# Second attention of a two-layer network: another layout for the transposed q and k

## The chip, the cores and the metric

The kernel runs on one core of a Trainium2 chip. The metric is the device time of one execution in microseconds (us). The engines are named as the profile names them: PE is TensorE (PEld its weight loads), DVE is VectorE, ACT is ScalarE, POOL is GpSimd and SP the engine that issues most transfers.

## What is computed

Two layers, each an attention and a feed-forward network, with a residual and a layer norm behind each of the four. There are 2 sequences of 512 tokens with 512 features. Only the attention of the second layer is touched by the change. It is unusual: for each token it attends over the 32 heads of that same token, not over other tokens.

```python
# x: [2, 512, 512]; H = 32 heads of D = 16 features
q = (x @ wq.T + bq).reshape(B, S, 32, 16)
k = (x @ wk.T + bk).reshape(B, S, 32, 16)
v = (x @ wv.T + bv).reshape(B, S, 32, 16)
scores = einsum('bshd,bstd->bsht', q, k) / 4        # 32 x 32 for each token
probs = softmax(scores, axis=-1)
context = einsum('bsht,bstd->bshd', probs, v)
x = layernorm(x + context)
```

## The kernel before

The 1024 tokens are 8 tiles of 128 tokens. Each engine has its own program, written out by hand in a fixed order; semaphores join them. No scheduler moves anything.

For the second attention the order on each engine follows a loop over s = 0..7, in which several tiles are in flight at once:

- **PE** runs `project1(s)` (q, k and v of tile s, 36 products of 128 x 128 by 128 x 512, lines 423, 425 and 427), `scores1(s-1)` (line 657), four transposes of the layer-normed x of an older tile (line 560) and `context1(s-2)` (line 674). The scores of tile 7 come later, between two halves of the second chunk of the last feed-forward network.
- **DVE** adds the bias to q and k while it copies them out of PSUM into `qpad` and `kpad` (line 1225). In these a head takes 32 columns, of which the last 16 are zero. `turn_qk` then transposes both in blocks of 32 x 32 (lines 1233 and 1236), so that features come onto the partitions and tokens into the columns: partition 32g + e holds feature e of the tokens 32g to 32g + 31. Then come the steps of other tiles: row maxima and their subtraction (`softmax1`, lines 1250 and 1251), the transpose of the probabilities (line 1257), the division (lines 1266 and 1268), the transpose of the context (line 1275), and the residual and layer norm (lines 1105 to 1118). With s = 7 `turn_qk` goes ahead of `softmax1`.
- **ACT** builds the block-diagonal k (`k_blocks`, four copies, line 934) that lets one product compute the scores of four tokens, each with its own k; likewise v (`v_blocks`, line 947). It also copies v out of PSUM (line 957), takes the exponential (line 962) and rounds x (line 845).
- **POOL** adds the bias to v (line 387), computes the deviations (line 327) and prepares weights.

A score product takes from `qT` the 32 heads of column i as the stationary operand and from `kbd` the 4 x 32 columns of the same i as the moving one, and writes 32 rows of PSUM. Four products (j = 0 to 3) go to four different groups of 32 rows, and so side by side. There are 32 such products for a tile. The trace has two records, each with its weight load, for each product: 64 for a tile.

What waits for what, around the change: `turn_qk(t)` waits for `kpad` and for the scores of the tile before; `k_blocks(t)` for kT; `scores1(t)` for kbd, for qT and for the subtraction of the tile before; `v_blocks(t-1)` follows `k_blocks(t)` on ACT; `context1` waits for `v_blocks`; `softmax1(t)` waits for the scores of tile t.

Of the kernel before, what the change touches and what calls it, by code (L numbers as in the profile page):

```python
# [28 lines left out]
P = 128  # L29
# [7 lines left out]
H1, E1 = 32, 16  # L37
# [19 lines left out]
F32, F32R, BF16 = mybir.dt.float32, mybir.dt.float32r, mybir.dt.bfloat16  # L57
# [18 lines left out]
def build(nc, xT, x, wqkv, bqkv, wo, eye, eye16, units, unit_scale, b1, ffn1_scale, out):  # L76
    with ExitStack() as ctx:
        def sb(name, shape, dt=F32, at=ctx):
            return at.enter_context(nc.sbuf_tensor(name, shape, dt))

        def sem(name):
            return ctx.enter_context(nc.semaphore(name))
# [68 lines left out]
        with ExitStack() as s2:  # L151
            w_qkv1 = sb("w_qkv1", [P, 3, KC, 2, D], F32R, s2)
            bias1 = sb("bias1", [P, 3, D], F32, s2)
            qpad = sb("qpad", [P, H1, 32], F32, s2)
            kpad = sb("kpad", [P, H1, 32], F32, s2)
            qT = sb("qT", [P, 32, H1], F32, s2)
            kT = sb("kT", [P, 32, H1], F32, s2)
            kbd = sb("kbd", [P, 32, 4, H1], F32, s2)
            vs = sb("vs", [P, E1, H1], F32, s2)
            vT = sb("vT", [P, 2, 32, E1], F32, s2)  # L160
            vbd = sb("vbd", [P, 32, 4, E1 + 1], F32, s2)
            mx1 = sb("mx1", [P, 32], F32, s2)
            pr = sb("pr", [P, 32, 32], F32, s2)
            prT = sb("prT", [P, 32, 32], F32, s2)
            rec1 = sb("rec1", [P, 32], F32, s2)
            cn = sb("cn", [P, E1, 32], F32, s2)
            ctx1 = sb("ctx1", [P, H1, E1], F32, s2)
# [56 lines left out]
        dve_qT, dve_kT, dve_vT = sem("dve_qT"), sem("dve_kT"), sem("dve_vT")  # L224
# [195 lines left out]
        def _(pe):  # L420
# [226 lines left out]
            def scores1(t):  # L647
                pe.wait_ge(dve_qT, t + 1)
                pe.wait_ge(act_kbd, t + 1)
                if t == 0:  # L650
                    pe.wait_ge(dve_xl, TILES + 6)
                if t:
                    pe.wait_ge(dve_sub, t)
                for s in range(8):
                    for j in range(4):
                        i = 4 * s + j
                        mm = nc.tensor.matmul(bank[4 + s // 4][32 * j:32 * j + 32, (s % 4) * P:(s % 4 + 1) * P],
                                              qT[:, i, :], kbd[:, i, :, :], start=True, stop=True,
                                              skip_group_check=True)
                mm.then_inc(pe_S1, 1)  # L660

# [100 lines left out]
            for s in range(TILES):  # L762
                project1(s)
                if s == 0:
                    transpose_x(1, 6, 6)
                    transpose_x(1, 7, 7)
                if s >= 1:
                    scores1(s - 1)
                if s >= 3:
                    transpose_x(2, s - 3, 3)  # L770
                if s >= 2:
                    context1(s - 2)

            def feed_forward1(w_lo):
                gate_up(1, 0, w_lo)
                gate_up(1, 1, w_lo, lambda: scores1(7))
                context1(6)
                gate_up(1, 2, w_lo)
                context1(7)
                transpose_x(2, 5, 4)  # L780
                gate_up(1, 3, w_lo)
                transpose_x(2, 6, 5)
                transpose_x(2, 7, 6)
                for k in range(4, len(GU1)):
                    gate_up(1, k, w_lo)
                down(1, lambda t: None, w_lo)
# [8 lines left out]
        def _(act):  # L795
# [110 lines left out]
            for k in range(3, len(GU0)):  # L906

                i = (k - 4) // 2
# [16 lines left out]
            def k_blocks(t):  # L925

                act.wait_ge(dve_kT, t + 1)
                if t == 0:
                    act.wait_ge(pool_pads, 2)
                else:  # L930
                    act.wait_ge(pe_S1, t)
                for g in range(4):
                    rows = slice(32 * g, 32 * g + 32)
                    ins = nc.scalar.copy(kbd[rows, :, g, :], kT[rows])  # L934
                ins.then_inc(act_kbd, 1)

            def v_blocks(t):
# [26 lines left out]
            for s in range(TILES):  # L964
                evacuate_v(s)
                if s >= 3:
                    x_hi(2 * TILES + s - 3, 3)
                if s == 7:
                    k_blocks(s)
                if s >= 1:  # L970
                    exp1(s - 1)
                if s < 7:
                    k_blocks(s)
                if s >= 1:
                    v_blocks(s - 1)
# [16 lines left out]
        def _(dve):  # L992
# [199 lines left out]
            for k in range(3, len(GU0)):  # L1192
# [7 lines left out]
                i = (k - 6) // 2  # L1200
# [27 lines left out]
            def turn_qk(t):  # L1228

                dve.wait_ge(dve_ke, t + 1)  # L1230
                if t:
                    dve.wait_ge(pe_S1, t)
                nc.vector.transpose(qT[:].rearrange("p i h -> p h i"), qpad[:]).then_inc(dve_qT, 1)
                if t:
                    dve.wait_ge(act_kbd, t)
                nc.vector.transpose(kT[:].rearrange("p i h -> p h i"), kpad[:]).then_inc(dve_kT, 1)  # L1236

            def turn_v(t):
                dve.wait_ge(pool_ve, t + 1)
# [38 lines left out]
            for s in range(TILES):  # L1278
                evacuate1(s, 0)
                if s >= 3:  # L1280
                    normalise(2 * TILES + s - 3)
                if s >= 1:
                    turn_v(s - 1)
                evacuate1(s, 1)
                if s == 0:
                    x_lo(TILES + 6, 6)
                    x_lo(TILES + 7, 7)
                if s == 7:
                    turn_qk(s)
                if s >= 1:  # L1290
                    softmax1(s - 1)
                if s >= 3:
                    x_lo(2 * TILES + s - 3, 3)
                if s < 7:
                    turn_qk(s)
                if s >= 1:
                    turn_probs(s - 1)
                if s >= 2:
                    context_divide(s - 2)
                    if s < 7:  # L1300
                        context_residual(s - 2)
# [93 lines left out]
```

## Time and profile before

| | |
|---|---|
| median of 3 runs | 614.67 us (613.65 to 616.68) |
| span of the profiled execution | 612.2 us |
| instructions | 9289 |
| busy: PE | 562.4 us (92%) |
| busy: DVE | 349.1 us (57%) |
| busy: ACT | 231.7 us (38%) |
| busy: POOL | 311.2 us (51%) |
| second attention, from its first product to the feed-forward network's fourth chunk | 357.8 to 498.4 us of the span |

The times of the three runs are the only ones that stand beside the span; the profiled execution's own time on the device is not listed apart. The span is 2.5 us under the median, which takes in what lies around the first and the last instruction. Below, a shift of the work in the trace is put onto the median as it is.

The shares of the table are averages over stages that have different limits. For the change the stretch of the second attention alone counts, so the rows further down are of that stretch.

### The profile page before, as it was taken

Reading aid. Unit: us, or ns where it says so; the run is one execution under the profiler, and the core shown is the slowest. Engines: PE = TensorE matmul, PEld = TensorE weight load, DVE = VectorE, ACT = ScalarE, POOL = GpSimd, SP = SyncE. Lnnn points to the kernel's source line nnn. Section 1 sums busy time; section 2 is a strip of 40 time slices with the busy share of each in tenths; the row PEclk is TensorE's granted clock in tenths of the full one; section 3 lists DMA queues with packets and bytes.
Section 4 is the critical chain, followed back from the end, with each engine's and each line's share of the span. In section 5 each row is a group of like instructions: output and inputs, shape, how many; then the busy total and the mean of one; then the engine's idle time right before and its main releaser. Section 6 shows DMA issues by size and latency. Waiting matters only on the chain.

```text
span 612.2 us, 9289 instructions
## 1 busy us (share of the span) xinstructions
PE 562.4 (92%) x3700; PEld 431.5 (70%) x3700; DVE 349.1 (57%) x498; ACT 231.7 (38%) x372; POOL 311.2 (51%) x293
## 2 busy tenths in 40 slices
PE   8877999999999999999999998887886879999996
PEld 6543454688888888888888876666764658888884
DVE  2899636653544544210035686999998785444066
ACT  0855766331222212210000136867778833333000
POOL 7792001108895766765696652222222139877611
PEclk9987999999999999999999999899896989999999
DMA  9321000005445341111132300000000003322112
GB/s 278 110 87 35 2 2 2 0 2 185 142 147 179 103 147 43 51 52 52 46 100 62 99 23 18 1 19 19 20 18 20 19 4 101 94 79 70 52 51 86
DMA packets 22926, 40.10 MB, mean 66 GB/s; under 512 B 2145, under 2 KB 4577, under 8 KB 22881
## 3 DMA queue, kind: packets, MB, share of 16 engines
q1 hardware_dynamic: 18368, 30.44, 16.5%
q10 hardware_dynamic: 4512, 9.04, 4.4%
q8 instruction: 31, 0.51, 0.3%
q14 instruction: 15, 0.11, 0.1%
HBM read 37.38 MB, written 2.10 MB: 64 GB/s over the span
## 4 chain that ended last, share of the span: by engine, by line
PE 64%; issue 21%; POOL 7%; DVE 5%; DMA 1%; ACT 1%; SPq 0%; POOLq 0%; DVEq 0%
PE banks L423 19%; PE banks L425 18%; PE banks L427 14%; DVE smax L1039 4%; PE banks L516 3%; PE banks L501 2%; POOL vs L387 2%; POOL ring L414 2%; PE banks L475 2%; POOL ring L410 1%; POOL rstd L327 1%; PE banks L439 1%; PE banks L551 1%; PE banks L560 1%; DMA b_qkv<-bqkv 1%
## 5 line engine op out<-in xcount | busy, mean ns | idle before, releaser
L423 PE MATMUL banks<-xh,ring 128*128 128x512 f32 x400 | 159.1, 398 | 6.2 <-issue 3.1
L425 PE MATMUL banks<-xl,ring 128*128 128x512 f32 x400 | 157.8, 395 | 0.3 <-issue 0.3
L327 POOL TENSOR_TENSOR rstd<-mv,half 128x1 f32<-128x1 f32 x32 | 19.6, 612 | 174.8 <-DVE mv L1112 174.8
L414 POOL TENSOR_TENSOR ring<-raw,ring 128x512 fp32r<-128x512 f32 x75 | 100.5, 1340 | 5.9
L423 PEld LDWEIGHTS banks<-xh,ring 128*128 128x128 f32 x400 | 76.4, 191 | 23.6 <-issue 6.1
L425 PEld LDWEIGHTS banks<-xl,ring 128*128 128x128 f32 x400 | 76.4, 191 | 17.0 <-issue 1.3
L427 PE MATMUL banks<-xh,ring 128*128 128x512 f32 x224 | 87.2, 389 | 0.0
L410 POOL TENSOR_TENSOR ring<-raw,uscale 128x512 fp32r<-128x512 f32 x42 | 44.6, 1061 | 58.2 <-PE banks L427 56.5
L427 PE MATMUL banks<-ring,hid 128*128 128x512 f32 x184 | 72.8, 396 | 0.0
L423 PE MATMUL banks<-ring,hid 128*128 128x512 f32 x184 | 72.7, 395 | 0.0
L862 ACT CAST hid<-hf 128x512 fp32r<-128x512 f32 x46 | 28.6, 621 | 112.2 <-DVE hf L1136 71.1
L1136 DVE TENSOR_TENSOR hf<-banks,sg 128x512 f32<-128x512 f32 x28 | 19.4, 692 | 67.0 <-PE banks L427 50.6
L1148 DVE TENSOR_TENSOR hid<-hf,hid 128x512 fp32r<-128x512 f32 x46 | 40.2, 876 | 30.2 <-ACT hid L862 30.2
L412 POOL TENSOR_TENSOR raw<-raw,uscale 128x512 f32<-128x512 f32 x42 | 48.7, 1159 | 0.0
L427 PEld LDWEIGHTS banks<-xh,ring 128*128 128x128 f32 x224 | 42.0, 188 | 8.7
L845 ACT CAST xh<-banks 128x512 fp32r<-128x512 f32 x24 | 13.5, 597 | 90.8 <-PE banks L560 90.6
L410 POOL TENSOR_TENSOR ring<-raw,ones 128x512 fp32r<-128x512 f32 x33 | 36.5, 1107 | 18.6 <-PE banks L425 14.6
L1105 DVE TENSOR_TENSOR z<-banks,x_tok 128x512 f32<-128x512 f32 x16 | 11.0, 690 | 61.2 <-PE banks L427 54.8
L1039 DVE TENSOR_REDUCE smax<-banks 128x1 f32<-128x512 f32 x64 | 40.7, 686 | 4.7 <-PE banks L475 4.2
L934 ACT COPY kbd<-kT 32x1024 f32<-32x1024 f32 x32 | 33.5, 1047 | 24.1 <-DVE kT L1236 23.8
L427 PEld LDWEIGHTS banks<-ring,hid 128*128 128x128 f32 x184 | 34.5, 187 | 8.5
L423 PEld LDWEIGHTS banks<-ring,hid 128*128 128x128 f32 x184 | 34.5, 187 | 8.3
(134 smaller groups left out, 971.3 us busy)
## 6 DMA issues: line engine op xcount, KB each, us to landing
raw<-units SPq DMA_DIRECT2D x87, 256.0 KB, 2.6
scan<-units ACTq DMA_DIRECT2D x8, 1024.0 KB, 6.1
x_tok<-x SPq DMA_DIRECT2D x1, 2048.0 KB, 10.7
out<-x_tok SPq DMA_DIRECT2D x8, 256.0 KB, 2.0
xT<-xT SPq DMA_DIRECT2D x4, 256.0 KB, 5.2
xT<-xT SPq DMA_DIRECT2D x1, 1024.0 KB, 8.1
bias<-b SPq DMA_DIRECT2D x1, 768.0 KB, 5.2
w_qkv<-wqkv ACTq DMA_DIRECT2D x1, 384.0 KB, 3.1
```

The source lines that it names most:

```text
L327: nc.gpsimd.tensor_tensor(rstd[:, n % 2:n % 2 + 1], mv[:, n % 2, 1:2], half[:], ALU.pow)\
L410: ins = nc.gpsimd.tensor_tensor(hi, w, by, ALU.mult)
L412: ins = nc.gpsimd.tensor_tensor(w, w, by, ALU.mult)
L414: nc.gpsimd.tensor_tensor(lo, w, hi.bitcast(F32), ALU.subtract).then_inc(w_ready, 1)
L423: nc.tensor.matmul(psum, sh, mh, start=first, stop=False)
L425: mm = nc.tensor.matmul(psum, sh, ml, start=False, stop=last and sl is None)
L427: mm = nc.tensor.matmul(psum, sl, mh, start=False, stop=last)
L862: nc.scalar.copy(hid(layer, j)[:, 0, b * N:(b + 1) * N], hf[:, kk % 2, :]).then_inc(act_hh, 1)
L934: ins = nc.scalar.copy(kbd[rows, :, g, :], kT[rows])
L1039: nc.vector.tensor_reduce(smax[:, t, h:h + 1], bank[n % 2], AX.X, ALU.max, negate=True).then_inc(dve_max, 1)
L1136: tt(h, bank[3], sg[:, kk % 2, :], ALU.mult).then_inc(dve_h, 1)
L1148: tt(h[:, 1, b * N:(b + 1) * N], hf[:, kk % 2, :], h[:, 0, b * N:(b + 1) * N].bitcast(F32), ALU.subtract).then_inc(dve_hl, 1)
```

## The change

The tiles `qT`, `kT` and `kbd` have their last axes in another order. Before, column index i (one token of each group of 32) came first and the head last: the 32 heads of one token were 32 neighbouring fp32 values, and a DVE transpose wrote its blocks with a step of 128 bytes between values. Now the head comes first and i last: a transpose writes each block of 32 x 32 as it comes, in one piece, and a score product reads its 32 stationary and its 128 moving columns with a step of 128 bytes. The copies into `kbd` write 1024 values in one piece where they wrote 32 pieces of 128 bytes. No instruction is added, taken away or moved on any engine, and no wait changes.

```diff
-            qT = sb("qT", [P, 32, H1], F32, s2)
-            kT = sb("kT", [P, 32, H1], F32, s2)
-            kbd = sb("kbd", [P, 32, 4, H1], F32, s2)
+            qT = sb("qT", [P, H1, 32], F32, s2)
+            kT = sb("kT", [P, H1, 32], F32, s2)
+            kbd = sb("kbd", [P, 4, H1, 32], F32, s2)
...
                         mm = nc.tensor.matmul(bank[4 + s // 4][32 * j:32 * j + 32, (s % 4) * P:(s % 4 + 1) * P],
-                                              qT[:, i, :], kbd[:, i, :, :], start=True, stop=True,
+                                              qT[:, :, i], kbd[:, :, :, i], start=True, stop=True,
                                               skip_group_check=True)
...
-                    ins = nc.scalar.copy(kbd[rows, :, g, :], kT[rows])
+                    ins = nc.scalar.copy(kbd[rows, g], kT[rows])
...
-                nc.vector.transpose(qT[:].rearrange("p i h -> p h i"), qpad[:]).then_inc(dve_qT, 1)
+                nc.vector.transpose(qT[:], qpad[:]).then_inc(dve_qT, 1)
...
-                nc.vector.transpose(kT[:].rearrange("p i h -> p h i"), kpad[:]).then_inc(dve_kT, 1)
+                nc.vector.transpose(kT[:], kpad[:]).then_inc(dve_kT, 1)
```

## Rows read from the trace of the kernel before

**Rows 1.** Busy time by engine in two stretches; PEclk is the granted clock.

```profile
core 0: us, PE busy (x) PEld busy (x) DVE busy (x) ACT busy (x) POOL busy (x), PEclk, DMA share, GB/s
380.00:396.00 16.00, 12.38 (x162) 10.20 (x163) 13.07 (x15) 14.40 (x33) 3.16 (x3) 0.89 0.00 1
414.49:430.18 15.69, 12.36 (x168) 9.84 (x168) 15.33 (x20) 11.59 (x24) 4.56 (x4) 1.00 0.07 18
```

**Rows 2.** Timeline, DVE, one tile's turn: start, us, instruction, idle before.

```profile
414.49 1.20 DVE L1250 TENSOR_REDUCE mx<-banks 128x32 f32<-128x1024 f32 x1
...
417.46 2.08 DVE L1233 STREAM_TRANSPOSE qT<-qpad 128x1024 f32<-128x1024 f32 x1
419.39 2.05 DVE L1236 STREAM_TRANSPOSE kT<-kpad 128x1024 f32<-128x1024 f32 x1
421.27 1.21 DVE L1257 STREAM_TRANSPOSE prT<-pr 128x1024 f32<-128x1024 f32 x1
422.41 0.32 DVE L1266 RECIPROCAL rec<-banks 128x32 f32<-128x32 f32 x1
...
430.18 1.20 DVE L1250 TENSOR_REDUCE mx<-banks 128x32 f32<-128x1024 f32 x1
```

**Rows 3.** Timeline, ACT, the same turn.

```profile
421.47 4.23 ACT L934 COPY kbd<-kT 32x1024 f32<-32x1024 f32 x4 [3.43 <-DVE kT L1236]
425.73 4.99 ACT L947 COPY vbd<-vT 32x128 f32<-32x128 f32 x16
430.74 1.06 ACT L957 COPY vs<-banks 128x512 f32<-128x512 f32 x1
431.60 0.63 ACT L845 CAST xh<-banks 128x512 fp32r<-128x512 f32 x1
432.67 1.06 ACT L962 ACTIVATE pr<-pr 128x1024 f32<-128x1024 f32 x1 [0.44 <-DVE pr L1251]
```

**Rows 4.** Timeline, PE, two turns.

```profile
396.76 1.96 PE L657 MATMUL banks<-kbd,qT 128*32 128x128 f32 x64
...
400.32 0.50 PE L423 MATMUL banks<-w_qkv,xh 128*128 128x512 f32 x1
...
408.35 0.40 PE L425 MATMUL banks<-w_qkv,xh 128*128 128x512 f32 x1
408.58 0.40 PE L427 MATMUL banks<-w_qkv,xl 128*128 128x512 f32 x1
...
425.80 1.95 PE L657 MATMUL banks<-kbd,qT 128*32 128x128 f32 x64 [0.92 <-issue]
428.81 0.66 PE L560 MATMUL banks<-ident,x_tok 128*128 128x128 f32 x4 [1.06 <-DVE x_tok L1118]
430.82 1.98 PE L674 MATMUL banks<-vbd,prT 128*32 128x68 f32 x64 [1.35 <-issue]
```

**Rows 5.** Line 657 over the whole span: count, shortest, median and longest in ns.

```profile
L657 PEld LDWEIGHTS banks<-kbd,qT x512: 106/110/110, 367.8 to 477.0; 128*32 128x32 f32 x171
L657 PE MATMUL banks<-kbd,qT x512: 269/273/297, 367.8 to 477.1; 128*32 128x128 f32 x171
```

**Rows 6.** Timeline, PE and then DVE, the first turns.

```profile
367.80 1.95 PE L657 MATMUL banks<-kbd,qT 128*32 128x128 f32 x64 [1.38 <-issue]
380.56 1.95 PE L657 MATMUL banks<-kbd,qT 128*32 128x128 f32 x64 [2.22 <-issue]
385.57 1.18 PE L674 MATMUL banks<-vbd,prT 128*32 128x68 f32 x64 [3.06 <-issue]
...
369.81 1.23 DVE L1250 TENSOR_REDUCE mx<-banks 128x32 f32<-128x1024 f32 x1 [4.37 <-PE banks L657]
382.57 1.22 DVE L1250 TENSOR_REDUCE mx<-banks 128x32 f32<-128x1024 f32 x1 [3.26 <-PE banks L657]
398.78 1.23 DVE L1250 TENSOR_REDUCE mx<-banks 128x32 f32<-128x1024 f32 x1 [1.05 <-PE banks L657]
```

**Rows 7.** Timeline, PE and DVE, the last scores and what follows.

```profile
475.45 1.95 PE L657 MATMUL banks<-kbd,qT 128*32 128x128 f32 x64
...
477.47 1.23 DVE L1250 TENSOR_REDUCE mx<-banks 128x32 f32<-128x1024 f32 x1 [3.19 <-PE banks L657]
...
498.36 0.50 PE L423 MATMUL banks<-xh,ring 128*128 128x512 f32 x1 [1.40 <-DVE xl L1088]
```

## The prediction, made before the changed kernel had run

> **What bounds the kernel now.** I read the busy time by stretch first, then one tile's turn on each engine in the timelines, then the start and the end of the stage. Over the span PE is busiest, but not in the second attention. In one steady turn of 15.69 us, from one row maximum to the next, DVE is busy 15.33 us and PE 12.36 [rows 1]; the small rest on DVE are gaps between instructions that no wait ends, for none of its rows there carries an idle time [rows 2]. PE idles in each turn for kbd or vbd (ACT) and for x_tok (DVE): 0.92, 1.06 and 1.35 us [rows 4]. ACT idles 3.43 us for kT and 0.44 for pr [rows 3]. So in the steady turns, which bring the maxima of tiles 3, 4 and 5, **DVE's own work is the bound**. In the first turns and at the end it isn't: there DVE waits 4.37, 3.26 and 1.05 us for the scores [rows 6], and 3.19 us for those of the last tile [rows 7]. In those places a chain is the bound: scores (PE), maximum, subtraction, the two transposes (DVE), four copies (ACT), scores of the next tile.
>
> **What the change takes away.** Both transposes write with a step of 128 bytes now and take 2.08 and 2.05 us. The transpose of the probabilities has the same size, reads and writes in one piece, and takes 1.21 us; the next instruction starts 1.14 us after it [rows 2]. The changed transposes are of that form, so I give them its price.
> - As a load on DVE: 1.93 + 1.88 us from start to start become 2 x 1.14, a gain of **1.53 us a turn**.
> - On the chain, from the start of the first to the end of the second: 1.93 + 2.05 = 3.98 becomes 1.14 + 1.21 = 2.35, a gain of **1.63 us**.
>
> The four copies into kbd take 4.23 us, 1.06 each for 1024 values; the exponential, in one piece on both sides, takes 1.06 for the same count [rows 3]. Pieces of 128 bytes cost nothing now, so writing in one piece gains nothing.
>
> **What it adds.** Call x the time by which the 64 score records of a tile (1.95 us [rows 4]) get longer. No row before shows PE reading with a wide step, neither as moving nor as stationary operand, so x is bounded.
> - From below: 0. The reads might keep their pace; nothing lets them get faster, as what is read now is already in one piece.
> - The nearest rows are those of other engines, and of writes: DVE 2.05 against 1.21 us (1.7 times), and on ACT the copy of v, which writes with a step of 128 bytes, 0.86 us from start to start, against 0.63 us of the cast of equal size, itself with the fixed part in it [rows 3]. Counted per value they are alike: 1.93 us / 1024 = 1.9 ns on DVE, 0.86 us / 512 = 1.7 ns on ACT. If PE too needs 1.7 ns for each moving value, a record of 128 columns takes 0.22 us; four run side by side, so 16 rounds take 3.5 us. The records start 1.95 - 0.27 = 1.68 us / 63 = 27 ns apart [rows 4, 5], 1.7 us in all; so x = 1.8 by that, and 1.2 to 1.4 by the ratio of 1.7 to 1.8.
> - From above: if a record reads its moving operand twice at that pace, 16 rounds take 7 us (x = 5.3); if the four groups of rows no longer run side by side, 64 x 107 ns = 6.8 us (x = 5.1).
>
> I take **x = 1.7**, a doubling, since it is what both engines show per value; 0 and 5.2 stay for the range. The weight load is also strided: a load takes 110 ns, of which four overlap, 27 ns each [rows 5]; doubled with the products it stays beside them, and I give it nothing of its own.
>
> [...]
>
> **The sum, in order of the stage.** Shifts against the trace before, negative is earlier.
> 1. First scores (367.80): kbd comes 1.63 earlier, but PE had waited only 1.38 [rows 6]: -1.38, and their end -1.38 + x.
> 2. Second scores wait for the chain: a further -1.63, so -3.0 + x at 380.56, and so the vbd behind kbd on ACT, the first context (385.57, 3.06 us of idle before it) and the projection behind that on PE. Third scores (396.76): -3.0 + x; their end, for which the maximum at 398.78 waits, **-3.0 + 2x**. DVE's wait of 1.05 us there is no limit, for what is before it comes earlier too.
> 3. Three turns bound by DVE, to the maxima of tiles 3, 4 and 5: 3 x -1.53 = -4.6, so -7.6 + 2x. This holds while PE's turn fits into 15.69 - 1.53 = **14.16 us**. PE's turn without idle: 396.76 to 400.32 (scores, transposes, context) 3.56, on to 408.58 8.26, and some 0.3 until what follows, 12.1 us [rows 4]. So x may be 2.0 before PE takes over; 1.7 leaves 0.3.
> 4. Once more the chain to kbd, -1.63: -9.3 + 2x. That carries vbd, the context of tile 5 and the first chunk of the feed-forward network, and with it the last scores (475.45), which wait for nothing [rows 7]. Their end: **-9.3 + 3x**.
> 5. The maximum at 477.47 waits for that end (3.19 us idle), DVE then works on to the last layer norms, and PE waits for it (1.40) at 498.36 [rows 7]. Behind that lies PE's own work to the end, which moves as a whole.
>
> With x = 1.7: -9.3 + 5.1 = **-4.2 us**. The span would be 608.0, the median 614.67 - 4.2 = **610.5**. What is late next: in the steady turns DVE still, with PE 0.3 us behind it. ACT needs 15.69 - 3.43 - 0.44 = 11.8 of 14.16 us and is no bound.
>
> Granted clock: in 380 to 396 its mean is 0.89, where in the steady turn it is 1.00 [rows 1]; PE had stood still for 2.22 and 3.06 us there [rows 6]. Shorter idle may give back part of that, longer reads may delay PE elsewhere where it has little spare: 1.5 us either way.
>
> **The rivals.**
> - **PE reads without a penalty** (x = 0): -9.3, 605.4 us. For it: nothing in the trace shows PE slowed by a step. Against it: all strided rows there are slower.
> - **PE becomes the bound and the kernel slower.** Place: the score products; it decides where x passes 2.0 in the steady turns, and the sum turns at about 2.4. Worked out for x = 5.1: the first context now waits for the second scores, +2.1 + 5.1 - 3.06 = +4.1 at the third scores; four turns of 12.1 + 5.1 = 17.2 against 29.04 + 2 x 15.69 = 60.4 us, +8.4; the idle behind the seventh scores (about 1.06 + 1.35) takes up 2.4 of the next 5.1, +2.7; the last scores +5.1. Sum **+20, 635 us**. For x = 3.4 (three times) the same steps give +0.7, +1.6, +1.0 and +3.4: +6.7, 621 us. [...] Against it: the records are fp32, of two parts each product, and may have room.
> - **The transposes don't get faster**, the cost being in fetching 32 pieces and not in writing: then only + 3x at the chain's three places, +5, 620 us. The transpose of prT speaks against it, which reads the same kind of tile.
>
> **How the numbers follow.** Little or no penalty (x under 0.8) 17%; about a doubling (0.8 to 2.4) 41%; more 40%, of it 28% near 5 and 12% between; transposes no faster 2%. A difference of 0.5% (3.1 us) is about what a measurement of this kernel can tell from no change. Faster by more: all of the first, three quarters of the second, 0.48. Within: the rest of the second and a little of the next, 0.15. Slower: 0.37. Cases of both signs hold most of the chance. The likeliest one's own range, for x from 1.2 to 2.2 with the clock, is 607 to 614. The range that should hold 8 in 10 reaches from x = 0 to x = 5.2: 605 to 635.
>
> **What would show it.** Lines 1233 and 1236 at 1.2 us each. Line 657: 64 records in 3.6 us, starting 54 ns apart. The steady turn 14.2 us, with DVE without waits; if PE is the bound, DVE's maxima wait for line 657 in every turn. Line 934 still 1.05. The last strided scores end 4 us earlier than before, and so does the end. I am wrong if the records start 27 ns apart, or 100, or if the weight load with its step becomes the pace instead of the product.

## The result, and the profile after

The changed kernel takes 624.74 us (median of 4 runs, 623.9 to 627.23) against 614.16 us before (median of 4 runs). The ratio is **1.0175, with a 95% interval of 1.0137 to 1.0213**: slower by some 10.6 us. Forecast was 610.5 us, faster by 4.2. The range of 605 to 635 us holds the time, the direction was wrong.

The profiled execution of the changed kernel took 627.23 us, its span 625.4 us. First the transposes, which are what the change is about on DVE. Count, shortest, median and longest in ns, over the whole span:

```profile
L1233 DVE STREAM_TRANSPOSE qT<-qpad x8: 1230/1235/1246, 361.1 to 468.9; 128x1024 f32<-128x1024 f32 x8
L1236 DVE STREAM_TRANSPOSE kT<-kpad x8: 1195/1202/1204, 362.3 to 470.1; 128x1024 f32<-128x1024 f32 x8
L934 ACT COPY kbd<-kT x32: 1042/1046/1055, 363.5 to 474.5; 32x1024 f32<-32x1024 f32 x32
```

They fell from 2.08 and 2.05 us [rows 2] to 1.24 and 1.20, and the copies into kbd kept their 1.05 us. The same view for the score products, to be held against [rows 5]:

```profile
L657 PEld LDWEIGHTS banks<-kbd,qT x512: 148/170/261, 368.1 to 488.6; 128*32 128x32 f32 x171
L657 PE MATMUL banks<-kbd,qT x512: 522/548/602, 368.1 to 489.0; 128*32 128x128 f32 x171
its engine sat idle before it (us, times) until:
  issue: 17.8, 92
who waited for it (us, times):
  DVE mx L1250: 30.3, 7
```

A record lasts 548 ns instead of 273, and DVE's row maxima wait 30.3 us in all for line 657, seven times of eight; in the kernel before it was 11.9 us in four waits. The timeline of PE in a steady turn and in the last one answers to [rows 4] and [rows 7]:

```profile
430.69 5.87 PE L657 MATMUL banks<-kbd,qT 128*32 128x128 f32 x64
436.49 0.66 PE L560 MATMUL banks<-ident,x_tok 128*128 128x128 f32 x4
437.08 1.16 PE L674 MATMUL banks<-vbd,prT 128*32 128x68 f32 x64
446.76 5.91 PE L657 MATMUL banks<-kbd,qT 128*32 128x128 f32 x64
...
483.65 5.88 PE L657 MATMUL banks<-kbd,qT 128*32 128x128 f32 x64
```

The 64 records take 5.87 us where they took 1.95. So **x is 3.92 us**, not 1.7. The turn is 446.76 - 430.69 = 16.07 us long and was 15.69, and the busy times in it show no idle time of PE (columns as in [rows 1]):

```profile
430.69:446.76 16.07, 16.07 (x169) 11.05 (x168) 14.29 (x19) 12.03 (x24) 4.83 (x4) 1.00 0.07 18
```

On DVE the waits stand where there were none in [rows 2]:

```profile
436.64 1.22 DVE L1250 TENSOR_REDUCE mx<-banks 128x32 f32<-128x1024 f32 x1 [1.48 <-PE banks L657]
...
452.75 1.22 DVE L1250 TENSOR_REDUCE mx<-banks 128x32 f32<-128x1024 f32 x1 [1.45 <-PE banks L657]
...
489.61 1.23 DVE L1250 TENSOR_REDUCE mx<-banks 128x32 f32<-128x1024 f32 x1 [9.48 <-PE banks L657]
```

DVE got what was promised and hands it on as waiting time; PE has become the bound. The stage reaches from its first projection to the product that starts at 498.36 in [rows 7]. Its first product before, and then its first product and the one that ends it after:

```profile
357.79 0.47 PE L423 MATMUL banks<-w_qkv,xh 128*128 128x512 f32 x1 [0.30 <-DVE qpad L1225]
```

```profile
359.54 0.47 PE L423 MATMUL banks<-w_qkv,xh 128*128 128x512 f32 x1 [0.32 <-DVE qpad L1225]
...
510.51 0.79 PE L423 MATMUL banks<-xh,ring 128*128 128x512 f32 x1 [1.40 <-DVE xl L1088]
```

It was 498.36 - 357.79 = 140.6 us long and is 510.51 - 359.54 = 151.0: +10.4 us, which is nearly all of the difference between the medians. The spans differ by 13.2 us; the other 2.8 lie ahead of the stage (1.75) and behind it (1.05), where both programs are the same. Differences of this size also appear between executions of one kernel: the spans of the four runs of the changed kernel reach from 622.1 to 625.4 us.

### The profile page after: what moved, and what is told of

It reads as the page before. It is cut to its first block, busy times and chain, and to the rows that moved or that the text cites. A ratio compares the mean times of both kernels' runs of the same rounds, so it can differ in the third digit from the quotient of the medians.

```text
span 625.4 us, 9289 instructions
## 1 busy us (share of the span) xinstructions
PE 591.7 (95%) x3700; PEld 441.6 (71%) x3700; DVE 338.2 (54%) x498; ACT 235.5 (38%) x372; POOL 313.1 (50%) x293
## 4 chain that ended last, share of the span: by engine, by line
PE 63%; issue 22%; POOL 7%; DVE 4%; ACT 2%; DMA 1%; SPq 0%; POOLq 0%; DVEq 0%
PE banks L423 19%; PE banks L425 18%; PE banks L427 14%; PE banks L516 3%; DVE smax L1039 3%; PE banks L501 2%; POOL vs L387 2%; POOL ring L414 2%; PE banks L439 2%; POOL ring L410 2%; POOL rstd L327 1%; PE banks L551 1%; PE banks L475 1%; PE banks L560 1%; DMA b_qkv<-bqkv 1%
## 5 line engine op out<-in xcount | busy, mean ns | idle before, releaser
L657 PE MATMUL banks<-kbd,qT 128*32 128x128 f32 x512 | 47.1, 552 | 0.6 <-issue 0.6
L947 ACT COPY vbd<-vT 32x128 f32<-32x128 f32 x128 | 41.8, 327 | 1.5
L427 PEld LDWEIGHTS banks<-ring,hid 128*128 128x128 f32 x184 | 34.5, 187 | 8.5
```

The costliest lines, as they stand in the source:

```text
L427: mm = nc.tensor.matmul(psum, sl, mh, start=False, stop=last)
L947: ins = nc.scalar.copy(to[:, :, g, j, 0:E1], vT[32 * g:32 * g + 32, t % 2].rearrange("p (s i) e -> p s i e", i=4)[:, :, j, :])
```

## The experiments

Open was why a score product takes three times as long, not twice. Theory **M**: fetching the moving columns sets the pace. Theory **W**: the strided weight load does. Then, for what makes M three and not two: the step in each stream, or the four streams that run side by side. "Block" means the 64 score records of one tile, and a "stream" the moving columns that one product reads.

The kernel before was run again beside the experiments. For the first four it took 615.7 us (median of 16 runs, 611.15 to 620.82), and their ratios stand against the same runs, without being exactly the quotient of the medians. Later it has one time beside each group, and so have the runs: such single times are too few for a verdict of some per cent, and what is concluded from them rests on the length of the block. In every trace all eight blocks lie within 0.1 us of the one shown.

### Which operand: only k, only q in the new layout

```diff
# against the kernel before: only k (the qT lines stay as before)
-            kT = sb("kT", [P, 32, H1], F32, s2)
-            kbd = sb("kbd", [P, 32, 4, H1], F32, s2)
+            kT = sb("kT", [P, H1, 32], F32, s2)
+            kbd = sb("kbd", [P, 4, H1, 32], F32, s2)
...
-                                              qT[:, i, :], kbd[:, i, :, :], start=True, stop=True,
+                                              qT[:, i, :], kbd[:, :, :, i], start=True, stop=True,
...
-                    ins = nc.scalar.copy(kbd[rows, :, g, :], kT[rows])
+                    ins = nc.scalar.copy(kbd[rows, g], kT[rows])
...
-                nc.vector.transpose(kT[:].rearrange("p i h -> p h i"), kpad[:]).then_inc(dve_kT, 1)
+                nc.vector.transpose(kT[:], kpad[:]).then_inc(dve_kT, 1)
```

> Only k in the new layout (kT, kbd), q as before: the 128 moving columns are 128 bytes apart, the 32 stationary ones lie in one piece. Theory M (the pace is set by fetching the moving columns): the 64 records of a tile take 5.9 us as in the changed kernel, PE bounds the turn at 16 us, and the time is near the changed kernel's, 624 to 626 us. Theory W (the pace is set by the weight load with its step): the block takes 1.95 us, kT 1.2 and qT 2.05 us, DVE and the chain gain 0.8 us a turn, 609 to 611 us. If the two reads add up on one path: something between, 3 to 5 us a block.

Measured: 624.97 us (median of 4 runs), ratio 1.0161 (1.011 to 1.0211). The timeline of PE, one block:

```profile
445.68 5.65 PE L657 MATMUL banks<-kbd,qT 128*32 128x128 f32 x64 [0.27 <-issue]
```

```diff
# against the kernel before: only q (the kT and kbd lines stay as before)
-            qT = sb("qT", [P, 32, H1], F32, s2)
+            qT = sb("qT", [P, H1, 32], F32, s2)
...
-                                              qT[:, i, :], kbd[:, i, :, :], start=True, stop=True,
+                                              qT[:, :, i], kbd[:, i, :, :], start=True, stop=True,
...
-                nc.vector.transpose(qT[:].rearrange("p i h -> p h i"), qpad[:]).then_inc(dve_qT, 1)
+                nc.vector.transpose(qT[:], qpad[:]).then_inc(dve_qT, 1)
```

> Only q in the new layout, k as before: the 32 stationary columns are 128 bytes apart, the moving ones in one piece. Theory M: block 1.95 us, qT 1.2 us, DVE and the chain gain 0.8 us a turn: first scores, second and third each 0.8 earlier, three turns of 0.77, 609 to 611 us. Theory W: block 5.9 us, 624 to 626 us. If the reads add up: between.

Measured: 610.56 us (median of 7 runs), ratio 0.9921 (0.9884 to 0.9958), faster by 0.8%. Its blocks and the record of the weight load:

```profile
437.47 2.02 PE L657 MATMUL banks<-kbd,qT 128*32 128x128 f32 x64
...
453.75 2.01 PE L657 MATMUL banks<-kbd,qT 128*32 128x128 f32 x64
```

```profile
L657 PEld LDWEIGHTS banks<-kbd,qT x512: 132/157/217, 366.7 to 473.4; 128*32 128x32 f32 x171
```

Theory W falls. A stationary operand with a step of 128 bytes lengthens the block by 0.07 us; the loads get longer (157 against 110 ns) but stay beside the products. With the moving operand alone the block takes 5.65 us, 3.70 of the 3.92 us of x; both operands together cost 0.15 us more than the two taken singly. And half of the change, the half on q, is a gain.

### How wide a step: groups of 2, 4, 8 and 16 tokens

Between "head last" and "token last" lie layouts in which groups of r tokens stand together. A transpose then writes runs of r values, and a product reads columns 4r bytes apart, q and k alike. With r = 2, against the kernel before:

```diff
-            qT = sb("qT", [P, 32, H1], F32, s2)
-            kT = sb("kT", [P, 32, H1], F32, s2)
-            kbd = sb("kbd", [P, 32, 4, H1], F32, s2)
+            qT = sb("qT", [P, 16, H1, 2], F32, s2)
+            kT = sb("kT", [P, 16, H1, 2], F32, s2)
+            kbd = sb("kbd", [P, 16, 4, H1, 2], F32, s2)
...
-                                              qT[:, i, :], kbd[:, i, :, :], start=True, stop=True,
+                                              qT[:, i // 2, :, i % 2], kbd[:, i // 2, :, :, i % 2], start=True, stop=True,
...
-                    ins = nc.scalar.copy(kbd[rows, :, g, :], kT[rows])
+                    ins = nc.scalar.copy(kbd[rows, :, g], kT[rows])
...
-                nc.vector.transpose(qT[:].rearrange("p i h -> p h i"), qpad[:]).then_inc(dve_qT, 1)
+                nc.vector.transpose(qT[:].rearrange("p a h b -> p h a b"), qpad[:].rearrange("p h (a b) -> p h a b", b=2)).then_inc(dve_qT, 1)
...
-                nc.vector.transpose(kT[:].rearrange("p i h -> p h i"), kpad[:]).then_inc(dve_kT, 1)
+                nc.vector.transpose(kT[:].rearrange("p a h b -> p h a b"), kpad[:].rearrange("p h (a b) -> p h a b", b=2)).then_inc(dve_kT, 1)
```

> [...] If any step costs the full price: block 5.9 us.

Measured: **605.9 us (median of 4 runs), ratio 0.9865 (0.9816 to 0.9914)**, faster than both kernels. First its transposes and products over the span, then two turns of its timelines:

```profile
L1233 DVE STREAM_TRANSPOSE qT<-qpad x8: 1233/1236/1249, 359.7 to 451.6; 128x1024 f32<-128x1024 f32 x8
L1236 DVE STREAM_TRANSPOSE kT<-kpad x8: 1196/1204/1206, 360.8 to 452.7; 128x1024 f32<-128x1024 f32 x8
```

```profile
L657 PE MATMUL banks<-kbd,qT x512: 273/277/307, 366.6 to 467.9; 128*32 128x128 f32 x171
```

```profile
433.39 2.02 PE L657 MATMUL banks<-kbd,qT 128*32 128x128 f32 x64
435.95 0.66 PE L560 MATMUL banks<-ident,x_tok 128*128 128x128 f32 x4 [0.53 <-DVE x_tok L1118]
437.87 1.15 PE L674 MATMUL banks<-vbd,prT 128*32 128x68 f32 x64 [1.27 <-issue]
447.56 2.07 PE L657 MATMUL banks<-kbd,qT 128*32 128x128 f32 x64
```

```profile
408.96 1.20 DVE L1250 TENSOR_REDUCE mx<-banks 128x32 f32<-128x1024 f32 x1
423.14 1.20 DVE L1250 TENSOR_REDUCE mx<-banks 128x32 f32<-128x1024 f32 x1
437.30 1.20 DVE L1250 TENSOR_REDUCE mx<-banks 128x32 f32<-128x1024 f32 x1
```

With runs of 8 bytes DVE's transposes take what they take in one piece (1236 and 1204 ns, 1235 and 1202 in the changed kernel), and a step of 8 bytes in both operands costs PE 0.1 us a block (2.02 to 2.07 against 1.95). The turn is 14.2 us with no wait on DVE.

> [...] If it is 128 bytes that cost and not 16: block 1.95 us, 605 us.

The same with r = 4. Measured: 609.82 us (median of 10 runs), ratio 0.992 (0.9891 to 0.9948). Its records, a block, and the busy times of a turn (columns as in [rows 1]):

```profile
L657 PE MATMUL banks<-kbd,qT x512: 401/413/437, 365.9 to 472.7; 128*32 128x128 f32 x171
```

```profile
450.72 3.99 PE L657 MATMUL banks<-kbd,qT 128*32 128x128 f32 x64
```

```profile
436.47:450.72 14.25, 14.25 (x170) 10.79 (x169) 13.89 (x19) 11.61 (x24) 4.58 (x4) 1.00 0.05 20
```

At 16 bytes the block doubles, 3.99 us against 1.95: x = 2.0. That lies between the 1.95 us of the expectation and the 5.87 of the changed kernel. The turn is 14.25 us, and PE has no idle time left in it. With r = 8 and r = 16:

> Groups of 8 tokens: columns 32 bytes apart. The earlier runs showed a block of scores of 2.0 us at 8 bytes, 4.0 at 16 and 5.9 at 128. [...]

> Groups of 16 tokens: columns 64 bytes apart. [...]

Their blocks (one run each, 610.18 and 612.77 us, beside 617.42 us of the kernel before), first at 32 and then at 64 bytes:

```profile
437.19 3.99 PE L657 MATMUL banks<-kbd,qT 128*32 128x128 f32 x64
```

```profile
438.85 4.03 PE L657 MATMUL banks<-kbd,qT 128*32 128x128 f32 x64
```

The price doesn't grow with the step from 16 to 64 bytes (3.99 to 4.03 us): it stays a doubling. At 128 bytes something is added to it (5.87 us).

### Alone or side by side

The same 32 products in another order: eight of one group of rows, then eight of the next, so that they mostly don't run side by side. Once on the changed kernel, once on the kernel before:

```diff
-                for s in range(8):
-                    for j in range(4):
+                for j in range(4):
+                    for s in range(8):
                         i = 4 * s + j
```

> The changed kernel with the 32 score products of a tile in another order: the 8 of one group of rows one after the other, so that four groups no longer run side by side for most of the block. Theory G (each stream is slowed by its own step, some threefold): 32 products alone take 4 times 5.4 us, about 20 us. Theory S (each stream alone keeps its pace of 4 x 53 ns a product, and only four streams together are too much for the memory): 6.8 to 7 us. Where a stream alone is doubled (as at 16 bytes) and the rest comes from four together: 13 to 14 us.

> The kernel before with the same other order of the score products, as the measure for the run beside it: one group of rows after the other at 4 x 53 ns a product, 6.8 to 7 us a block of 64 records, against 1.95 side by side. If the block stays at 1.95 us, the order of issue does not decide what runs side by side.

One block of the changed kernel (668.81 us, one run), and one of the kernel before (632.33 us, one run) in this order:

```profile
450.76 11.67 PE L657 MATMUL banks<-kbd,qT 128*32 128x128 f32 x64
```

```profile
451.12 5.93 PE L657 MATMUL banks<-kbd,qT 128*32 128x128 f32 x64 [1.10 <-issue]
```

In turn, the step of 128 bytes makes the block 11.67 / 5.93 = 1.97 times as long. Side by side it makes it 5.87 / 1.95 = 3.0 times as long. So at 128 bytes a stream alone is doubled, which is what four side by side show at 16 to 64 bytes; the rest, from 4.0 to 5.9 us, comes only with several streams at once.

Both blocks are shorter than expected (6.8 to 7 us, and 13 to 14). The first records of a block, all of one group, show the pace of a stream that has no neighbour yet. First the changed kernel (window 450.7 to 452.5), then the kernel before (451.1 to 452.0), both in turn:

```profile
450.76 1.95 PE L657 MATMUL banks<-kbd,qT 128*32 128x128 f32 x8
```

```profile
451.12 1.14 PE L657 MATMUL banks<-kbd,qT 128*32 128x128 f32 x9 [1.10 <-issue]
```

With the length of the last record taken off (395 and 273 ns, the medians of these two runs), 7 steps take 1.56 us and 8 take 0.87: records start 222 ns apart instead of 109, 2.0 times. At these paces 64 records would take 14.2 and 7.0 us; that the blocks are shorter means that groups still overlap in part, in both runs alike.

### Streams that start further apart, and padded rows

Two ways to pull the streams or their columns apart at this wide step. First the four products side by side take tokens 8 apart, not neighbours. The scores then stand in another order than the rest of the program takes them in, so the output is another one, and the run is worth its times alone:

```diff
                     for j in range(4):
-                        i = 4 * s + j
+                        i = s + 8 * j
```

> The changed kernel, step 128 bytes, but the four products side by side take tokens i = s, s+8, s+16, s+24 instead of four neighbours, so that their columns start 32 bytes apart and not 4 (the scores then stand in another order than the rest of the program takes them in, so the output is another one). [...]

```profile
435.54 3.72 PE L657 MATMUL banks<-kbd,qT 128*32 128x128 f32 x64
```

The block fell to 3.72 us (607.23 us, one run, beside 611.61 us of the kernel before), a little under the 4.0 of the steps of 16 to 64 bytes; why it is under is open. Then the rows of kbd are padded, with the neighbours as they were:

```diff
-            kbd = sb("kbd", [P, 4, H1, 32], F32, s2)
+            kbd = sb("kbd", [P, 4, H1, 36], F32, s2)
...
-                    ins = nc.scalar.copy(kbd[rows, g], kT[rows])
+                    ins = nc.scalar.copy(kbd[rows, g, :, 0:32], kT[rows])
```

> [...] Theory 'the wider the slower': 5.9 us or more. The copies into kbd write pieces of 128 bytes and should stay at 1.05 us; time 610 to 613 us if the block is 4.0.

> [...]

Blocks at 144 bytes (612.43 us, one run) and, with rows of 48 values, at 192 bytes (615.78 us, one run):

```profile
438.18 4.02 PE L657 MATMUL banks<-kbd,qT 128*32 128x128 f32 x64
```

```profile
441.68 4.12 PE L657 MATMUL banks<-kbd,qT 128*32 128x128 f32 x64
```

"The wider the slower" falls: the block took 4.02 us at 144 bytes and 4.12 at 192, against 5.87 at 128. Of the steps tried, only 128 bytes brought the threefold time, and there only with four streams that start 4 bytes apart; with starts 32 bytes apart the block took 3.72 us. Why 128 bytes stands out these runs do not show. No step of 256 bytes was run, and no starts 16 bytes apart.

The blocks of the runs side by side, in one table. The four streams start 4 bytes apart at steps of 16 bytes and more, except where it says otherwise. At 4 bytes they start 512 bytes apart, at 8 bytes in pairs that lie 1024 bytes apart:

| moving columns apart | block of 64 records | factor |
|---|---|---|
| 4 bytes (before) | 1.95 us | 1 |
| 8 | 2.05 | 1.05 |
| 16, 32, 64 | 3.99, 3.99, 4.03 | 2.05 |
| 144, 192 | 4.02, 4.12 | 2.06, 2.11 |
| 128, streams 32 bytes apart | 3.72 | 1.9 |
| 128, streams 4 bytes apart (the change) | 5.87 | 3.0 |

## Why the prediction was wrong, step by step

- **What bounds the kernel before: right.** The run with pairs of tokens shortens DVE's two transposes and changes next to nothing on PE, and its turn fell from 15.69 to 14.2 us, as step 3 of the sum had it (14.16).
- **What the change takes away: right.** 1.24 and 1.20 us for the transposes against the 1.21 that were taken from the transpose of prT; nothing on the copies.
- **The terms of the sum other than x: near.** With x = 0.1 (pairs) the sum -9.3 + 3x gives -9.0 us; measured are -8.3 by the ratio of 0.9865 and -9.8 by the medians. With x = 2.0 (groups of 4) it gives -3.3; measured are -4.9 by the ratio of 0.992 and -5.9 by the medians. The prediction had allowed 1.5 us for the clock. So it is x that carries the miss of 10.6 + 4.2 = 14.8 us.
- **The size of x: this is the term that failed.** It was taken as 1.7 us, a doubling, from the time per value of DVE and ACT. It is 3.92: 64 records take 5.87 us and not 3.6, and start (5.87 - 0.55) / 63 = 84 ns apart and not 54. The doubling itself is what a stream alone shows (1.97 times) and what every step from 16 to 64 bytes shows (4.0 us a block), so the price per value of DVE and ACT was near; that PE pays it for the same reason no run shows. What the term left out is that four streams read neighbouring columns at once. With a step of 128 bytes and starts 4 bytes apart this adds another 1.9 us (5.87 against the 4.0 of the steps of 16 to 64 bytes). The prediction let the four streams run side by side at no cost of their own. Of the ends for x, the upper one counted on the four groups no longer running side by side (6.8 us a block) or on each record reading its operand twice (7); the block is 5.87, between the ends.
- **The weight load at nothing: right within 0.2 us.** It costs 0.07 us a block alone, and 5.87 - 5.65 = 0.22 beside strided moving columns.
- **The sum with the measured x.** By the rival's steps, for x = 3.92: the third scores are held by the first context, -3.0 + 2 x 3.92 - 3.06 = +1.8; four turns of 12.1 + 3.92 = 16.0 instead of 60.4 us in all, +3.7; +3.92 - 2.4 = +1.5; the last scores +3.92. That makes +10.9 us; the stage measured +10.4 and the medians +10.6. The closeness is in part luck, for two departures in it nearly cancel. Taken singly, and with the stage's later start of 1.75 us taken off: second scores +0.9 by the sum, 383.17 - 1.75 - 380.56 = +0.86 measured; the turn 16.0 by the sum, 16.07 measured. The third scores came at 398.51 - 1.75 - 396.76 = +0.0 and not +1.8. Most of that is the clock: from the first context to the third scores PE does the same work without a pause, in 396.76 - 385.57 = 11.19 us before and 398.51 - 388.79 = 9.72 after, and the granted clock in 380 to 396 is 1.00 where it was 0.89 [rows 1]. PE had been idle for 0.60 us ahead of it, where it had stood still for 2.22 and 3.06. The prediction had left that open at 1.5 us. On the way to the last scores, which came at 483.65 - 1.75 - 475.45 = +6.45 and not +7.0, 1.2 us of it was lost again: 0.3 in the four turns (462.88 - 398.51 = 64.4 us against 60.4), and 0.9 behind the seventh scores, where the idle time took up 1.5 us of x and not 2.4.
- **Which case it was.** The rival in which PE becomes the bound, at its point between "three times" (x = 3.4, 621 us) and x = 5.1 (635 us); the part between a doubling and 5 had been given 12%. That the range of 605 to 635 us holds the time is owed to its width. The rival's threshold of 2.0 for the steady turn is borne out: at x = 2.0 (16 bytes) PE has no idle time left in the turn, and the kernel was still faster, 0.992. The 2.4 for the sum lies between x = 2.0, faster, and x = 3.7 (only k), slower; no run came nearer.

PE around the second scores of the changed kernel, with the first records of the first context (window 388.7 to 389), and the row of the stretch 380 to 396, for the clock:

```profile
383.17 5.86 PE L657 MATMUL banks<-kbd,qT 128*32 128x128 f32 x64 [0.60 <-issue]
...
388.79 0.42 PE L674 MATMUL banks<-vbd,prT 128*32 128x68 f32 x12
```

```profile
380.00:396.00 16.00, 15.40 (x166) 11.00 (x165) 8.83 (x11) 12.66 (x23) 1.63 (x1) 1.00 0.00 1
```

## What to carry to other kernels

When a layout moves a step from a writer to a reader, cost the reader by what it does at once: here, at 128 bytes, four streams side by side took 3.0 times as long and streams mostly in turn 1.97 times, and of the steps tried 128 bytes with neighbouring starts was the worst by far (5.87 us a block, the others up to 4.12). Look for a layout between the two before choosing: with pairs of values standing together both sides kept their pace or nearly so here (DVE 1.2 us, PE 2.05 us a block), which gave 1.35% where the full change cost 1.75%. And put the operand with the wide step on the stationary side if one must have it: with 32 stationary and 128 moving columns it cost 0.07 us a block there, against 3.7 us on the moving side.

## What the runs showed of the hardware

- The score products, with a moving operand in fp32, nearly kept their pace at a step of 8 bytes (2.05 against 1.95 us a block) and took about twice the time at 16, 32, 64, 144 and 192 bytes (3.99 to 4.12 us). At 128 bytes they took about twice the time too (3.72 us with starts 32 bytes apart, 1.97 times in turn), but three times with four streams that start 4 bytes apart (5.87 us).
- DVE wrote runs of 8 bytes in a transpose as fast as one piece (1204 against 1202 ns), single values with a step of 128 bytes in 1.7 times the time (2.05 us [rows 2]).
- ACT and DVE took longer beside a threefold block. In the changed kernel ACT's 16 copies into vbd took 5.68 us beside a block of scores, 4.99 before [rows 3]; an instruction of line 1108 on DVE took 0.84 us, 0.69 in the same kernel elsewhere. In the run with streams 32 bytes apart these copies took 5.03 and the instruction 0.70 us. The wide step of the moving columns alone doesn't do it: with only k in the new layout the block is nearly as long (5.65 us), and the copies took 5.13 us. So most of it needs the strided q as well. The cause was not tested by itself. From the timelines of ACT and DVE of the changed kernel, then of the run with spread streams, then of ACT with only k changed:

```profile
446.30 5.68 ACT L947 COPY vbd<-vT 32x128 f32<-32x128 f32 x16
...
446.38 0.84 DVE L1108 BATCH_NORM_STATS2 stats<-z 128x6 f32<-128x512 f32 x1
```

```profile
449.11 5.03 ACT L947 COPY vbd<-vT 32x128 f32<-32x128 f32 x16
...
449.22 0.70 DVE L1108 BATCH_NORM_STATS2 stats<-z 128x6 f32<-128x512 f32 x1
```

```profile
445.60 5.13 ACT L947 COPY vbd<-vT 32x128 f32<-32x128 f32 x16
```
